# The first causal step of a hybrid attention kernel by halves of queries: its rows of maxima turned straight onto their partitions, and the second batch's statistics spread over the first chain

## The chip, the cores and the metric

The kernel runs on one core of one Trainium2 chip. The metric is the device time of one execution in microseconds (us); less is better.

## The reference, cut to what matters

One decoder-like layer on x of 2 batches x 1024 rows x 128 columns. Only stage A, the causal attention, is touched by the change.

```python
x = x + attn_a(layernorm(x))
x = x + ffn(layernorm(x))
x = x + attn_b(layernorm(x))
x = x + ffn(layernorm(x))

qkv = einsum('btc,oc->bto', x, W) + b
att = softmax(where(causal, q @ k.T / sqrt(8), -inf))
y = att @ v
```

## The kernel before, in words

Stage A is cut into `STEPS_A` = 8 steps, q = 0 to 7: for each of 2 batches four groups of `QUAD` = 4 heads. For each step a pair of stacks in SBUF (`qst`, `kst`, three of each, used in turn) holds queries and keys as three bf16 parts each in 72 rows, so that one bf16 matmul gives the fp32 product.

A step has three kinds of work on TensorE:

- **Maxima** (`maximum`, L1574; VectorE L941). 22 units `MAX_UNITS` = (tile of queries t, first head, heads): one unit each for t = 0 and 1, two each for t = 2 and 3, four each for t = 4 to 7. TensorE makes the scores of 128 queries against 128(t+1) keys, adds the causal mask by a matmul with the identity, and VectorE reduces them to the negated row maximum in `neg`. The results go through a ring of two slots of two PSUM banks (`RING`, `turn_free` L1504): unit k waits until unit k-2 is reduced.
- **Rows of maxima.** `split_maxima` (L955) splits `neg` into three bf16 parts (`nparts`), TensorE turns them (L1592), `copy_rows` (L967) copies them to `nT`, and SP sends them by three DMAs into rows 72 to 74 of `qst` (`load_rows`, L642), opposite to rows of ones in `kst`. So the score matmul of 75 rows gives score minus maximum.
- **Scores, exponentials, weights.** `PROB_UNITS`: 38 units; units 0 to 10 belong to the first half of queries (c = 0), 11 to 37 to the second. `score` (L1614) makes keys x queries in one of three banks, ScalarE takes the exponential (L1391), POOL masks the diagonal ones (L743), and `weigh` (L1635) multiplies by the values, group by group (12 groups, the first four of c = 0), into bank 7; `copy_out` (L1393) takes it.

**The order of the work** is laid out by hand. Each engine has a list of items with planned times, sorted once (`pe_order`, `dve_order`, `act_order`, `pool_order`, L243 to L289), and each engine runs its list strictly in order. `max_time(0, k)` spreads step 0's maxima over 20 to 41 of the plan by their widths; the scores of step q begin at `start_a(q)` = 47 + 30 q plus a table's offset; the maxima of step q+1 go among the scores of step q, and in step 0 the first five at 46.5. `FIRST_AT` (L222) gives the plan's times of the projections of batch 1 and of the turn of the quantised weight (`wq`) among step 0's maxima.

**The prologue.** VectorE makes mean and variance of batch 0 in two halves (L885 to L903), the chain of the first step's stacks follows (L924 to L933: bf16 parts of 96 x 512 in turns with ScalarE, sent by SP at L655 and L657), then batch 1's statistics (L923, L934 to L939). ScalarE has a fixed list ahead of its planned one (L1343 to L1382): the first chain's copies, batch 0's queries, keys and values and their parts, the root of batch 1's variances (L1370), the eight normalised row tiles of batch 1 (L1307), the cast of the quantised weight (L1361) and its copy (L1362), and then the same for batch 1. The first exponential stands behind it all. POOL makes constants (L684 to L700) and the last parts (L701 to L718); `first_low(1)` waits for step 0's parts of maxima (L724).

`keep_busy` (L1523) issues matmuls of 512 columns whose result nobody uses: one in front of each of step 0's maxima, six in front of the turn of step 0's rows (L1590), six in front of the first score (L1623).

Of the kernel before, what the change touches and what calls it, by code (L numbers as in the profile page):

```python
# [5 lines left out]
F32 = mybir.dt.float32  # L6
# [19 lines left out]
MROWS = ROWS + PARTS  # L26
COPIES = PARTS * QUAD * HD_A
# [34 lines left out]
PROB_SLOTS = NU // 2  # L62

# [152 lines left out]
def first_projections(lag):  # L216
# [5 lines left out]
FIRST_AT = [("v", (0, 0), 2.0), ("v", (0, 1), 3.5), ("wq", 0, 5.0), ("hT", (1, 0), 5.6), ("hT", (1, 1), 6.6), ("q", (1, 0), 8.0),  # L222
            ("q", (1, 1), 9.5), ("k", (1, 0), 11.0), ("k", (1, 1), 12.5), ("v", (1, 0), 14.0), ("v", (1, 1), 15.5)]
# [19 lines left out]
def pe_order():  # L243

    items = []
    for q in range(STEPS_A):
        items += [(max_time(q, k), "a", "max", (q, k)) for k in range(NM + 1)]
        items += [(score_time(q, u), "a", "score", (q, u)) for u in range(NU)]
        items += [(weigh_time(q, g), "a", "weigh", (q, g)) for g in range(NG)]
        items.append((gather_time(q), "a", "gather", (q, 0)))  # L250
    items += [(MAX_START + offset, "p", name, k) for name, k, offset in FIRST_AT]
    items += f_items("PE") + g_items(G_PE) + local_items(B_PE) + first_projections(0.0)
    return ordered(items)


def dve_order():

    items = []
    for q in range(STEPS_A):
        items += [(max_time(q, k) + 0.6, "a", "max", (q, k)) for k in range(NM)]  # L260
        items.append((max_time(q, NM - 1) + 0.65, "a", "parts", (q, 0)))
        items.append((max_time(q, NM) + 0.6, "a", "rows", (q, 0)))
        items.append((gather_time(q) + 0.6, "a", "divide", (q, 0)))
    items.append((STEP_START + 2.0, "a", "zero", (0, 0)))
# [14 lines left out]
def pool_order():  # L279
# [6 lines left out]
    items += [(STEP_START + 5.0 + 6.0 * k + 3.0 * i, "a", "bias", (i, k)) for i in range(BATCH) for k in range(4)]  # L286
# [14 lines left out]
for _what, _name, _at in PE_ORDER:  # L301
    if _what == "a" and _name in ("max", "gather"):
        COUNT[_name, _at] = len(COUNT)
        RING[_name, _at] = len(RING_KEYS)
# [27 lines left out]
for _key, _bank in ((("hT", 0, 0), 1), (("hT", 0, 1), 2), (("q", 0, 0), 4), (("q", 0, 1), 5), (("k", 0, 0), 6), (("k", 0, 1), 7),  # L332
                    (("v", 0, 0), 4), (("v", 0, 1), 5), (("wq",), 6), (("hT", 1, 0), 7), (("hT", 1, 1), 6), (("q", 1, 0), 4), (("q", 1, 1), 5),
                    (("k", 1, 0), 6), (("k", 1, 1), 7), (("v", 1, 0), 4), (("v", 1, 1), 5)):
# [85 lines left out]
def build(nc, x, w, b, norm_w, w_q, w_k, w_v, w_out, scorer_w, scorer_b, ffn_w, ffn_s, ffn_b, out):  # L420
# [3 lines left out]
    with ExitStack() as whole:  # L424
# [30 lines left out]
        nT = mem.new("nT", [QUAD * PARTS * TILES, 2, P], BF16)  # L455
        ainv = mem.new("ainv", [P, TILES, QUAD], F32)
# [95 lines left out]
        last_varied, last_rooted, kept_busy = sem("last_varied"), sem("last_rooted"), sem("kept_busy")  # L552
# [14 lines left out]
        biasr_made, wTr_copied, bcolr_copied, rep_ready = sem("biasr_made"), sem("wTr_copied"), sem("bcolr_copied"), sem("rep_ready")  # L567
        rep_full, rep_hi, rep_rest, rep_mid, rep_lo = ([sem(f"rep_{n}{side}") for side in "qk"] for n in ("full", "hi", "rest", "mid", "lo"))
# [52 lines left out]
        def _(sp):  # L621
# [4 lines left out]
            sp.wait_ge(onesb_made, 1)  # L626
            for i in range(STACKS):
# [31 lines left out]
            load_rows(0)  # L659
# [21 lines left out]
        def _(pool):  # L681
# [18 lines left out]
                               pattern=[[PICKED, 4]], channel_multiplier=-1).then_inc(strip_made, 1)  # L700
            def first_rest(i):  # L701
# [8 lines left out]
            def first_low(i):  # L710

                for side in range(2):
# [10 lines left out]

            pool.wait_ge(neg_chain, 4)  # L724
            first_low(1)
# [138 lines left out]
            for what, name, at in POOL_ORDER:  # L864
                if name == "mask":
                    mask(*at)
                elif name == "own":
# [13 lines left out]
        def _(dve):  # L881
# [37 lines left out]
            for k in range(2):  # L919
                first_moments(k, 0, range(HALF * k, HALF * (k + 1)))  # L920
                first_rows(k)
            dve.wait_ge(x_in[2], 16)
# [11 lines left out]
            chain(*[dve.bn_stats(raw[:, t], xs[:, 1, t]) for t in range(HALF, TILES)])  # L934
            chain(*[dve.bn_aggr(mv[:, 1, t], raw[:, t]) for t in range(TILES)])
            dve.tensor_scalar(root_t[:, 1], mv[:, 1, :, 1], 1e-5, None, ALU.add).then_inc(varied, 1)
            dve.wait_ge(rooted, 3)
            chain(dve.reciprocal(rstd[:, 1], root_t[:, 1]))
            dve.scalar_tensor_tensor(first_shift[:], mv[:, 1, :, 0], -1.0, rstd[:, 1], ALU.mult, ALU.mult).then_inc(inverted_first, 1)  # L939
# [15 lines left out]
            def split_maxima(q):  # L955

                dve.wait_ge(max_drained, COUNT["max", (q, NM - 1)] + 1)
                np_ = nparts[:, q % 2]
                dve.tensor_copy(np_[:, 0], neg[:, q % 2]).then_inc(neg_chain, 1)
                dve.wait_ge(neg_chain, q * 4 + 1)  # L960
                dve.tensor_tensor(nrest[:], neg[:, q % 2], np_[:, 0], ALU.subtract).then_inc(neg_chain, 1)
                dve.wait_ge(neg_chain, q * 4 + 2)
# [946 lines left out]
```

## Time and profile before

| | |
|---|---|
| median of 3 runs | 617.89 us (616.46 to 619.91) |
| the profiled execution | 614.38 us |
| its span, first to last instruction | 612.4 us |
| mean granted clock of TensorE in it | 0.973 |
| busy, share of the span: TensorE / VectorE / ScalarE / POOL | 92% / 72% / 66% / 39% |

The durations used below come from that one profiled execution. PE is TensorE, PEld its weight loads, DVE VectorE, ACT ScalarE, POOL GpSimd, SP the engine that issues most DMAs. A row of the order in time gives start in us, busy us, engine, line of the kernel, operation, output and inputs with shapes, the count of instructions merged, and in brackets the idle time before and what ended it. The granted clock is a share of 2.4 GHz.

### The profile page before, as it was taken

Reading aid. Unit: us, or ns where it says so; the run is one execution under the profiler, and the core shown is the slowest. Engines: PE = TensorE matmul, PEld = TensorE weight load, DVE = VectorE, ACT = ScalarE, POOL = GpSimd, SP = SyncE. Lnnn points to the kernel's source line nnn. Section 1 sums busy time; section 2 is a strip of 40 time slices with the busy share of each in tenths; the row PEclk is TensorE's granted clock in tenths of the full one; section 3 lists DMA queues with packets and bytes.
Section 4 is the critical chain, followed back from the end, with each engine's and each line's share of the span. In section 5 each row is a group of like instructions: output and inputs, shape, how many; then the busy total and the mean of one; then the engine's idle time right before and its main releaser. Section 6 shows DMA issues by size and latency. Waiting matters only on the chain.

```text
span 612.4 us, 13347 instructions
## 1 busy us (share of the span) xinstructions
PE 561.5 (92%) x4840; PEld 349.3 (57%) x4840; DVE 442.9 (72%) x1263; ACT 406.0 (66%) x902; POOL 240.6 (39%) x470
## 2 busy tenths in 40 slices
PE   6898999999999898999988999999999999999973
PEld 2453434444444343423556777687778778777753
DVE  5777678788789988868477768469936667567565
ACT  4862567676667675798465677766567777677762
POOL 2253525132232443515021856874234353352422
PEclk8898699999999999999998999999999999999988
DMA  3340504154504140000000000000000000000000
GB/s 106 90 60 23 66 3 65 17 88 138 71 20 61 26 56 3 2 1 2 2 2 1 2 2 2 1 2 2 2 1 2 2 19 2 2 19 2 1 19 17
DMA packets 14565, 15.27 MB, mean 25 GB/s; under 512 B 2878, under 2 KB 10049, under 8 KB 14501
## 3 DMA queue, kind: packets, MB, share of 16 engines
q1 hardware_dynamic: 13951, 14.17, 12.4%
q8 instruction: 38, 0.62, 0.4%
q10 hardware_dynamic: 550, 0.26, 0.2%
q14 instruction: 26, 0.21, 0.1%
HBM read 3.67 MB, written 1.05 MB: 8 GB/s over the span
## 4 chain that ended last, share of the span: by engine, by line
PE 64%; DVE 18%; ACT 10%; issue 4%; POOL 3%; DMA 1%; POOLq 0%; DVEq 0%; ACTq 0%
PE PS L1652 9%; PE PS L1608 8%; PE PS L1631 7%; PE PS L1762 6%; DVE neg L953 5%; PE PS L1784 5%; PE PS L1799 4%; PE PS L1831 4%; PE PS L1758 4%; PE PS L1840 3%; PE PS L1822 2%; ACT pr L1471 2%; PE PS L1611 2%; ACT probs L1391 2%; DVE sums L1177 1%
## 5 line engine op out<-in xcount | busy, mean ns | idle before, releaser
L1391 ACT ACTIVATE probs<-PS 128x512 f32<-128x512 f32 (+1 forms) x304 | 156.7, 579 | 86.8 <-PE PS L1631 86.2
L953 DVE TENSOR_REDUCE neg<-PS 128x1 f32<-128x640 f32 (+7 forms) x176 | 174.1, 1025 | 39.0 <-PE PS L1611 38.1
L743 POOL TENSOR_SCALAR_AFFINE_SELECT probs<-probs 128x128 f32<-128x128 f32 (+2 forms) x176 | 60.2, 347 | 146.2 <-ACT probs L1391 141.1
L1471 ACT ACTIVATE pr<-pr,nmin 128x160 f32<-128x160 f32 x256 | 88.0, 419 | 25.7 <-DVE nmin L1165 25.7
L1608 PE MATMUL PS<-kst,qst 72*128 72x512 bf16 (+3 forms) x384 | 99.0, 336 | 6.5 <-DVE neg L953 4.8
L1631 PE MATMUL PS<-qst,kst 75*128 75x512 bf16 (+3 forms) x384 | 97.4, 334 | 3.0 <-ACT probs L1391 2.6
L1165 DVE CUSTOM_DVE_ANT_0 pr<-PS,masks 128x160 f32<-128x160 f32 x256 | 65.0, 319 | 24.9 <-PE PS L1784 24.6
L1652 PE MATMUL PS<-probs,va 128*9 128x512 f32 (+3 forms) x768 | 75.0, 492 | 2.9 <-ACT oT L1405 2.8
L1177 DVE TENSOR_REDUCE sums<-pr 128x6 f32<-128x960 f32 (+1 forms) x48 | 49.9, 1040 | 36.9 <-ACT pr L1471 36.1
L1608 PEld LDWEIGHTS PS<-kst,qst 72*128 72x128 bf16 x384 | 34.1, 100 | 52.3 <-DVE neg L953 25.1
L861 POOL TENSOR_TENSOR pr<-pr,inv 128x768 f32<-128x768 f32 (+1 forms) x42 | 56.5, 1344 | 0.0
L1631 PEld LDWEIGHTS PS<-qst,kst 75*128 75x128 bf16 x384 | 32.6, 100 | 39.2 <-ACT probs L1391 25.4
L860 POOL TENSOR_TENSOR prg<-pr,inv 128x192 f32<-128x192 f32 (+1 forms) x42 | 20.3, 482 | 87.3 <-DVE inv L1179 87.1
L1611 PE MATMUL PS<-causal,identb 128*128 128x128 bf16 x256 | 53.6, 224 | 0.0
L1784 PE MATMUL PS<-kT,qT 64*128 64x160 f32 x512 | 45.0, 317 | 0.7 <-DVE vg L1136 0.7
L1450 ACT ACTIVATE pT<-PS 128x512 f32<-128x512 f32 x64 | 36.1, 594 | 12.6 <-PE PS L1799 12.6
L1799 PE MATMUL PS<-ident,pr 128*128 128x128 f32 x256 | 38.0, 285 | 3.7 <-ACT pgT L1447 3.0
L1784 PEld LDWEIGHTS PS<-kT,qT 64*128 64x128 f32 x512 | 37.3, 193 | 6.5 <-issue 5.6
L1831 PE MATMUL PS<-pT,vw 128*64 128x128 f32 x512 | 38.2, 282 | 0.2 <-ACT pT L1450 0.2
L1762 PE MATMUL PS<-hT,wq 128*128 128x128 f32 x256 | 36.9, 287 | 0.3 <-ACT probs L1391 0.3
L1840 PEld LDWEIGHTS PS<-wo,boT 128*128 128x128 f32 x256 | 30.8, 192 | 10.1 <-issue 6.6
L1611 PEld LDWEIGHTS PS<-causal,identb 128*128 128x128 bf16 x256 | 25.4, 99 | 18.8 <-issue 2.4
(212 smaller groups left out, 849.9 us busy)
## 6 DMA issues: line engine op xcount, KB each, us to landing
qst<-parts SPq DMA_DIRECT2D x63, 64.0 KB
kst<-parts SPq DMA_DIRECT2D x63, 64.0 KB
out_dram<-xs SPq DMA_DIRECT2D x3, 256.0 KB, 2.2
qst<-partsr SPq DMA_DIRECT2D x6, 96.0 KB
kst<-partsr SPq DMA_DIRECT2D x6, 96.0 KB
xs<-in_L_attn_a_x_dram SPq DMA_DIRECT2D x2, 256.0 KB, 3.5
xs<-in_L_attn_a_x_dram SPq DMA_DIRECT2D x1, 512.0 KB, 6.1
wk<-in_L_attn_b_w_k_dram SPq DMA_DIRECT2D x1, 512.0 KB, 5.2
```

What stands on the lines that cost most here:

```text
L953: dve.tensor_reduce(neg[:, q % 2, h0:h0 + nh, t], src, X, ALU.max, negate=True).then_inc(max_drained, 1)
L1165: ins = dve.tensor_tensor_reduce(pr[par][:, h0 + h], PS[:, slot + h % 2, KEYS * (h // 2):KEYS * (h // 2 + 1)], masks[at[0]][:, at[1]], 1.0 ...
L1391: act.activation(probs[:, at % PROB_SLOTS, 0:nh * wide], PS[:, SCORE_BANK[q, u], 0:nh * wide], ACT.Exp).then_inc(exped, 1)
L1471: ins = act.activation(pr[par][:, h], pr[par][:, h], ACT.Exp, bias=nmin[:, par, h:h + 1], scale=-1.0)
L1608: mm = pe.matmul(PS[:, bank, at:at + ws], qst[i][0:ROWS, h, P * t:P * (t + 1)], kst[i][0:ROWS, h, s0:s0 + ws], start=True, stop=not last_p ...
L1611: mm = pe.matmul(PS[:, bank, at + ws - P:at + ws], identb[:], causal[:], start=False, stop=True)
L1631: mm = pe.matmul(PS[:, bank, n * wide:(n + 1) * wide], kst[i][0:MROWS, h0 + n, P * j:P * (j + 1)], qst[i][0:MROWS, h0 + n, lo_:lo_ + wide] ...
L1652: mm = pe.matmul(PS[32 * h:32 * h + VCOLS, 7, lo_ - BANK * c:BANK], va[:, q // GROUPS, q % GROUPS, j, h], probs[:, s, (h % per) * wide:(h ...
L1762: mm = pe.matmul(bank[:, P * r:P * (r + 1)], (wq if name[0] == "q" else wk)[:, c:c + P], h, start=True, stop=True)
L1784: mm = pe.matmul(PS[:, slot + half, KEYS * k:KEYS * (k + 1)], qT[rows, par, h0 // 2 + k], kT[rows, par, h0 // 2 + k], start=True, stop=True)
L1799: mm = pe.transpose(bank[:, P * r:P * (r + 1)], src, ident[:])
L1831: mm = pe.matmul(out_of(s, g, r), vw[:, s % 2, 4 * g + r], pT[:, 4 * g + r], start=False, stop=True, skip_group_check=True)
```

## The change

Step 0 is done in two halves of queries (tiles 0 to 3, units 0 to 5 of the maxima; tiles 4 to 7). After the first half's maxima their parts are made (`nfirst`), TensorE turns them by sixteen small transposes, one for each head and tile, that write to PSUM partitions 96 to 98, and ScalarE copies them from there into partitions 96 to 98 of `qst[0]`: no DMA. Step 0's score matmuls take 99 rows; POOL sets partitions 64 to 95 of both stacks to zero first and 96 to 98 of `kst[0]` to one. The two turns are entries of the ring. The first half's scores and weighed groups move among the maxima. The projections of batch 1 move closer together, the turn of `wq` behind them, and its cast to the end of ScalarE's fixed list. Batch 1's statistics move in pieces into the first chain, their end behind the third maximum of VectorE's list. `first_low(1)` moves among the masks. The filler matmuls stay only in front of maxima 0 to 5. Steps 1 to 7 keep their way.

```diff
+FIRST_ROW = 96
+FIRST_HALF = [t for t, *_ in MAX_UNITS].index(TILES // 2)
+FIRST_SCORES = [PROB_GROUPS[g][0] for g, *_ in PROB_UNITS].index(1)
 def score_time(q, u):
+    if q == 0 and u < FIRST_SCORES:
+        return MAX_START + 13.0 + 0.6 * u
 def weigh_time(q, g):
+    if q == 0 and g < HALF:
+        return STEP_START - 7.0 + 2.0 * g
-FIRST_AT = [("v", (0, 0), 2.0), ("v", (0, 1), 3.5), ("wq", 0, 5.0), ("hT", (1, 0), 5.6), ("hT", (1, 1), 6.6), ("q", (1, 0), 8.0),
-            ("q", (1, 1), 9.5), ("k", (1, 0), 11.0), ("k", (1, 1), 12.5), ("v", (1, 0), 14.0), ("v", (1, 1), 15.5)]
+FIRST_AT = [("v", (0, 0), 2.0), ("v", (0, 1), 3.5), ("hT", (1, 0), 4.7), ("hT", (1, 1), 5.6), ("q", (1, 0), 6.6),
+            ("q", (1, 1), 7.6), ("k", (1, 0), 8.6), ("k", (1, 1), 9.6), ("v", (1, 0), 10.6), ("v", (1, 1), 11.6), ("wq", 0, 12.4)]
# pe_order
+    items += [(max_time(0, FIRST_HALF + 2) - 0.05, "a", "half", (0, 0)), (max_time(0, NM), "a", "half", (0, 1))]
# dve_order
+    items.append((max_time(0, FIRST_HALF - 1) + 0.65, "a", "parts", (0, 0)))
+    items.append((max_time(0, 2) + 0.65, "a", "second", (0, 0)))
+    items.append((MAX_START + 13.6, "a", "zero", (0, 0)))
# act_order
+    items.append((max_time(0, NM) + 0.5, "a", "half", (0, 1)))
# pool_order
+    items += [(STEP_START + 9.0 + 7.0 * side, "a", "low", (side,)) for side in range(2)]
...
# SP
             sp.wait_ge(onesb_made, 1)
+            sp.wait_ge(first_filled, 2)
...
             load(1)
-            load_rows(0)
             load(2)
# POOL, behind strip
+            for n, stack in enumerate((qst[0], kst[0])):
+                if n:
+                    pool.wait_ge(first_filled, n)
+                pool.memset(stack[64:FIRST_ROW].rearrange("p h s -> p (h s)").bitcast(F32), 0.0).then_inc(first_filled, 1)
+            pool.wait_ge(first_filled, 2)
+            pool.memset(kst[0][FIRST_ROW:FIRST_ROW + PARTS], 1.0).then_inc(first_filled, 1)
...
-            pool.wait_ge(neg_chain, 4)
-            first_low(1)
# VectorE
             dve.wait_ge(x_in[2], 16)
-            chain(*[dve.bn_stats(raw[:, t], xs[:, 1, t]) for t in range(HALF)])
+            second_stats(range(2))
...
-                for side in (k, 1 - k):
-                    rep_rests(side, k)
+                if k == 0:
+                    second_stats(range(2, 5))
+                else:
+                    chain(*[dve.bn_aggr(mv[:, 1, t], raw[:, t]) for t in range(TILES)])
+                rep_rests(k, k)
+                if k == 0:
+                    second_stats(range(5, TILES))
+                rep_rests(1 - k, k)
...
+            def second_rstd():
+                dve.tensor_scalar(root_t[:, 1], mv[:, 1, :, 1], 1e-5, None, ALU.add).then_inc(varied, 1)
+                dve.wait_ge(rooted, 3)
...
             def zero_outputs():
-                taken(dve, ("k", 1, 1))
-                dve.wait_ge(kept_busy, 1)
+                taken(dve, ("wq",))
# ScalarE
+            def take_first_rows(half):
+                r = RING["half", (0, half)]
+                act.wait_ge(first_turned_rows, half + 1)
+                for two in range(2):
+                    act.activation(qst[0][FIRST_ROW:FIRST_ROW + PARTS, 2 * two:2 * two + 2, BANK * half:BANK * (half + 1)],
+                                   PS[FIRST_ROW:FIRST_ROW + PARTS, 2 * (r % 2) + two, :].bitcast(BF16)..., ACT.Copy)
...
                 if i == 1:
-                    act.wait_ge(w64_in, 16)
-                    act.activation(wbf[:], w64[:, :, 0], ACT.Copy).then_inc(w_cast, 1)
-                    act.activation(wqT[:], ready(act, ("wq",))...)
                     for k in range(2):
                         first_turned(1, k)
+                    take_first_rows(0)
...
+                if i == 1:
+                    act.wait_ge(w64_in, 16)
+                    act.activation(wbf[:], w64[:, :, 0], ACT.Copy).then_inc(w_cast, 1)
+                    act.activation(wqT[:], ready(act, ("wq",))...)
# TensorE
+            def first_rows_of(half):
+                r = RING["half", (0, half)]
+                turn_free(r)
+                pe.wait_ge(neg_chain, 4 * half + 4)
+                for h in range(QUAD):
+                    for t in range(HALF):
+                        mm = pe.transpose(PS[FIRST_ROW:FIRST_ROW + PARTS, 2 * (r % 2) + h // 2, ...], nfirst[:, half, :, h, t], identb[:])
+                mm.then_inc(first_turned_rows, 1)
...
-                    if q == 0:
-                        pe.wait_ge(bank_taken[7], PROJECT_USES[7])
-                        keep_busy(6)
...
-                if q == 0:
+                if q == 0 and k < FIRST_HALF:
                     keep_busy(1, 2 * s)
...
+                rows = MROWS if q > 0 else FIRST_ROW + PARTS
                 if (q, u) == (0, 0):
-                    keep_busy(6).then_inc(kept_busy, 1)
+                    pe.wait_ge(first_filled, 3)
+                if q == 0 and u in (0, FIRST_SCORES):
+                    pe.wait_ge(first_rows, 2 if u == 0 else 4)
```

## Rows read from the trace of the kernel before

**Rows 1.** Busy us by stretch: length, PE, PEld, DVE, ACT, POOL, granted clock, DMA.

```profile
26.00:30.00 4.00, 4.00 (x20) 2.48 (x19) 2.10 (x4) 4.00 (x11) 1.68 (x2) 0.57 0.11 27
60.00:91.00 31.00, 29.70 (x187) 12.17 (x186) 21.25 (x26) 18.10 (x35) 11.29 (x26) 0.83 0.29 38
64.00:74.00 10.00, 10.00 (x41) 4.35 (x42) 5.29 (x7) 5.02 (x11) 7.00 (x14) 0.50 0.58 73
121.00:151.00 30.00, 29.71 (x247) 13.66 (x245) 24.56 (x31) 21.23 (x43) 9.01 (x26) 1.00 0.47 111
```

**Rows 2.** TensorE in order of time, steps 0 and 1 (scores L1631, weighed groups L1652).

```profile
60.22 0.57 PE L1631 MATMUL PS<-qst,kst 75*128 75x512 bf16 x1
...
68.86 1.06 PE L1631 MATMUL PS<-qst,kst 75*128 75x512 bf16 x2
...
92.43 0.60 PE L1631 MATMUL PS<-qst,kst 75*128 75x128 bf16 x5
...
100.52 0.59 PE L1631 MATMUL PS<-qst,kst 75*128 75x512 bf16 x2
...
101.68 1.04 PE L1652 MATMUL PS<-probs,va 128*9 128x512 f32 x8
...
104.94 1.48 PE L1652 MATMUL PS<-probs,va 128*9 128x384 f32 x24
...
121.61 0.60 PE L1631 MATMUL PS<-qst,kst 75*128 75x128 bf16 x5
```

**Rows 3.** VectorE in order of time: reductions of step 0, parts, reductions of step 1.

```profile
24.29 2.67 DVE L953 TENSOR_REDUCE neg<-PS 128x4 f32<-128x512 f32 x3
...
45.41 2.09 DVE L953 TENSOR_REDUCE neg<-PS 128x1 f32<-128x896 f32 x2 [0.51 <-PE PS L1611]
47.72 4.61 DVE L953 TENSOR_REDUCE neg<-PS 128x1 f32<-128x1024 f32 x4 [0.22 <-PE PS L1611]
...
53.02 0.19 DVE L965 TENSOR_TENSOR nparts<-nrest,nparts 128x32 bf16<-128x32 f32 x1
...
54.03 3.65 DVE L953 TENSOR_REDUCE neg<-PS 128x4 f32<-128x512 f32 x4 [0.25 <-PE PS L1611]
```

**Rows 4.** ScalarE in order of time: the fixed list and the first exponential.

```profile
20.23 1.24 ACT L1317 ACTIVATE qk<-PS,bcol 128x512 f32<-128x512 f32 x2
...
23.29 0.21 ACT L1266 ACTIVATE root_t<-root_t 128x8 f32<-128x8 f32 x1 [0.77 <-DVE root_t L936]
...
24.54 3.18 ACT L1307 ACTIVATE xn<-xs,first_shift,rstd 128x128 f32<-128x128 f32 x8
...
30.87 0.79 ACT L1339 ACTIVATE va<-PS 128x128 f32<-128x128 f32 x4 [0.42 <-PE PS L1545]
...
32.56 0.33 ACT L1361 ACTIVATE wbf<-w 128x128 bf16<-128x128 int32 x1
...
48.84 1.28 ACT L1391 ACT_TABLE_LOAD   x1
60.83 0.60 ACT L1391 ACTIVATE probs<-PS 128x512 f32<-128x512 f32 x1 [10.70 <-PE PS L1631]
```

**Rows 5.** TensorE in order of time: a pause, and the first projection of batch 1.

```profile
25.02 0.39 PE L1526 MATMUL PS<-causal,identb 128*128 128x512 bf16 x1 [2.86 <-DVE neg L953]
...
35.70 1.08 PE L1542 MATMUL PS<-ahT,wT 128*128 128x512 f32 x2
```

**Rows 6.** VectorE and POOL in order of time, at the start and at 336 us.

```profile
2.65 0.94 POOL L690 MEMSET onesb<- 3x1024 bf16 x1
...
8.41 0.17 DVE L895 TENSOR_SCALAR root_t<-mv 128x4 f32<-128x4 f32 x1
...
11.52 0.75 DVE L928 TENSOR_SCALAR qkr<-PS,bcolr 96x512 f32<-96x512 f32 x1 [0.56 <-PE PS L1565]
...
335.91 1.47 POOL L861 TENSOR_TENSOR pr<-pr,inv 128x768 f32<-128x768 f32 x1
...
336.21 1.19 DVE L1062 TENSOR_SCALAR root_t<-mv 128x8 f32<-128x8 f32 x1
```

More of the change, by code:

```diff
@@ L246, in pe_order @@
     for q in range(STEPS_A):
-        items += [(max_time(q, k), "a", "max", (q, k)) for k in range(NM + 1)]
+        items += [(max_time(q, k), "a", "max", (q, k)) for k in range(NM + 1 if q else NM)]
         items += [(score_time(q, u), "a", "score", (q, u)) for u in range(NU)]
@@ L303 @@
         COUNT[_name, _at] = len(COUNT)
+        RING[_name, _at] = len(RING_KEYS)
+        RING_KEYS.append((_name, _at))
+    elif _name == "half":
         RING[_name, _at] = len(RING_KEYS)
@@ L708, in first_rest, with first_low @@
                                            ALU.subtract).then_inc(rest_made[i][side], 1)
-            def first_low(i):
-                for side in range(2):
+            def first_low(i, sides=range(2)):
+                for side in sides:
                     for k in range(2):
@@ L866, in _ @@
                     mask(*at)
+                elif name == "low":
+                    first_low(1, at)
                 elif name == "own":
@@ L921, in _, with second_stats @@
                 first_rows(k)
+            def second_stats(ts):
+                chain(*[dve.bn_stats(raw[:, t], xs[:, 1, t]) for t in ts])
             dve.wait_ge(x_in[2], 16)
-            chain(*[dve.bn_stats(raw[:, t], xs[:, 1, t]) for t in range(HALF)])
+            second_stats(range(2))
             dve.wait_ge(bcolr_copied, 2)
@@ L929, in _ @@
                                   ALU.mult, ALU.add).then_inc(rep_full[0], 1)
-                for side in (k, 1 - k):
-                    rep_rests(side, k)
+                if k == 0:
[6 more added lines that the diff above has]
+                rep_rests(1 - k, k)
                 for side in (k, 1 - k):
                     rep_lows(side, k)
[L934 to L939, printed above, removed]
+            def second_rstd():
+                dve.tensor_scalar(root_t[:, 1], mv[:, 1, :, 1], 1e-5, None, ALU.add).then_inc(varied, 1)
+                dve.wait_ge(rooted, 3)
+                chain(dve.reciprocal(rstd[:, 1], root_t[:, 1]))
+                dve.scalar_tensor_tensor(first_shift[:], mv[:, 1, :, 0], -1.0, rstd[:, 1], ALU.mult, ALU.mult).then_inc(inverted_first, 1)
             def maximum(q, k):
@@ L1238, in _ @@
                 elif name == "parts":
-                    split_maxima(at[0])
+                    split_maxima(*at)
                 elif name == "rows":
                     copy_rows(at[0])
+                elif name == "second":
+                    second_rstd()
                 elif name == "zero":
@@ L1481, in _ @@
             for what, name, at in ACT_ORDER:
-                if what == "a":
+                if name == "half":
+                    take_first_rows(1)
+                elif what == "a":
                     (exponential if name == "exp" else copy_out)(*at)
@@ L1509, in turn_free @@
                         taken(pe, before)
+                    elif before[0] == "half":
+                        pe.wait_ge(first_rows, 2 * before[1][1] + 2)
                     else:
@@ L1587, in maximum @@
                 if k == NM:
[L1588 to L1591 removed]
+                    pe.wait_ge(neg_chain, q * 4 + 8)
                     pe.transpose(PS[0:96, 2 * s, 0:P // 2].bitcast(BF16),
@@ L1630, in score @@
                 for n in range(nh):
-                    mm = pe.matmul(PS[:, bank, n * wide:(n + 1) * wide], kst[i][0:MROWS, h0 + n, P * j:P * (j + 1)],
-                                   qst[i][0:MROWS, h0 + n, lo_:lo_ + wide], start=True, stop=True)
+                    mm = pe.matmul(PS[:, bank, n * wide:(n + 1) * wide], kst[i][0:rows, h0 + n, P * j:P * (j + 1)],
+                                   qst[i][0:rows, h0 + n, lo_:lo_ + wide], start=True, stop=True)
                 mm.then_inc(scored, 1)
@@ L1878, in _ @@
                     maximum(*at)
+                elif name == "half":
+                    first_rows_of(at[1])
                 elif name == "score":
```

61 lines of the change are left out of this document (37 added, 24 removed).

## The prediction, made before the changed kernel was run

> **What bounds the kernel now.** I read the busy shares by stretch first. In the full causal steps TensorE is busy 29.7 of 30 us at a granted clock of 1.00, and VectorE 24.6; step 0 (60 to 91 us) has the same 29.7 busy us on TensorE, but at 0.83, with ten of them at 0.50, which is 1.2 GHz [rows 1]. So from 60 us on the span is TensorE's list of work at whatever clock it is granted. Next, TensorE's rows in order of time: the first score stands at 60.22, score unit 11 (the first of the second half of queries) at 68.86, step 1's first at 92.4; a step later unit 11 stands at 100.52 and step 2 begins at 121.6 [rows 2]. From unit 11 to the next step that is 23.6 us in step 0 and 21.1 in step 1, so the slow clock costs 2.5 us there. Then VectorE: before 60 us it is the bound. Its reductions for step 0 run from 24.29 to 52.33, the parts of the maxima are ready at 53.2, and step 1's reductions begin at 54.03 [rows 3]. Last ScalarE: its prologue, all projections of both batches, is a fixed list in front of the first exponential and ends at 48.8; after it only the table load stands until 60.83 [rows 4]. So the wait that the change aims at is 53.2 to 60.2 us: rows turned, copied, sent by SP's queue, and six filler matmuls.
>
> **The change part by part, first without one effect that I add at the end.**
>
> *Statistics.* Six bn_stats (0.22 each) and eight bn_aggr (0.64 together) move into gaps in which VectorE waited for ScalarE's copies; the gaps were 0.83, 0.71 and 0.92 us, the pieces are 0.65, 0.65 and 0.64. I cost them at nothing. If a gap is 0.1 too short, that 0.1 is on the first chain. The first reduction then starts when its matmuls end, 21.3, not 24.29: 3.0 us early [rows 3]. But the rest of that work (variance, root, reciprocal, shift) now stands behind reductions 0, 1 and 2 (0.69, 1.23, 0.96), so ScalarE's root comes at 24.7 instead of 23.29, and everything on ScalarE after it is 1.4 us late: its list is in order, keys and the eight rows of batch 1 stand behind that root [rows 4]. Reductions 0 to 5 end at 28.8, the first half's parts at 29.7 (four small operations, 0.85, the last of which ends at 53.2 now [rows 3]).
>
> *TensorE's order.* I worked the planner's times out. Between the maxima 7 and 8 now stand q(1,0) and the first half's sixteen transposes; behind maximum 14 stands the turn of the quantised weight (wq), then scores 0 to 10 among maxima 15 to 21, one group of weights, the second half's transposes, three groups, then twelve maxima of step 1 ahead of score 11. Two waits follow. First, q(1,0) needs ScalarE's copy of hT(1,0). From its root to the end of its list for batch 0 ScalarE took 23.29 to 32.56, 0.42 of that a wait [rows 4], so now 24.7 + 8.85 = 33.55, and TensorE stands until 34.1. Reductions 6 and 7 are done by 31.8; VectorE idles. Then q(1,0) 0.9 [rows 5], the transposes 16 x 0.056 = 0.9 at 2.4 GHz and twice that at 1.2. A pause of 2.86 us at 25 us was followed by 26 to 30 us at 0.57 [rows 1, 5], and this one is 3.4, so I take the middle: 36.8.
>
> Second, wq. ScalarE now casts that weight only after its whole list for batch 1, and TensorE stops there in order. ScalarE's list: two copies of the rows, 1024 elements each. 512 elements took 0.60 [rows 4]; with a fixed part of 0.2 that is 1.0 each, bounds 0.6 (only fixed) and 1.2. That gives 38.8. Then queries, high, keys, high, middle, values, middle: batch 0's took 20.23 to 32.56, less the waits of 0.77 and 0.42, 0.11 for the root and 3.1 for the eight rows of batch 1 [rows 4], so 7.9, the cast 0.33, about 0.5 of waits for TensorE: 47.5. Turn and copy 0.5: 48.0. The table load of 1.28 [rows 4], hidden now, then stands in front of the first exponential: 49.3. In the meantime VectorE has finished reduction 14 and stands; it also waits for that same copy before it zeroes the output bank (0.48).
>
> *Rest of the maxima.* Reductions 15 to 21 from 48.4: six of them took 45.41 to 52.33 now, and one more of 1.1 and small waits make 8.2, so 56.6 against 52.33 [rows 3]. The eleven scores (2.1 us) and the first weighed group lie inside, in place of the filler matmuls taken out; their exponentials (5.5 us) end at about 55, on a ScalarE that stood idle. This part is hidden.
>
> *Start of step 1's maxima.* Parts 0.85, transposes 0.9, three weighed groups 1.42 that stand ahead in the order, the first maximum 0.46: reductions of step 1 begin at 60.3 instead of 54.03, 6.3 us later. The wait that went (rows by SP's queue and six filler matmuls, 53.8 to 60.2) did not stand in front of those reductions but beside the first five. The copies of the second half's rows (2.0) end at 60.4; step 1's second maximum shares their buffer and is on time. SP's queue loses three small issues, and its loads for step 2 wait for POOL's last subtractions, now among the masks; both are done by 66, needed at 80: nothing.
>
> *Score 11.* Twelve maxima stand ahead of it and the buffer holds two, so it comes when reduction 9 is done: 0.59 + 1.13 + 2 x 0.87 + 2 x 1.13 + 4 x 0.73 and 1.0 of gaps is 9.6, then 0.5: 70.4 against 68.86. That is 1.5 later. From there on the list is today's without the first half's weighed groups, 0.98 + 1.42 = 2.4 us [rows 2]. The slow clock I leave at today's 2.5 us. Sum: +1.5 - 2.4 = -0.9 us at step 1's start, and the steps behind it only shift.
>
> *The effect left out.* POOL now sets 32 partitions of two stacks to zero and three to one, right behind its constants, from 4.4 us. The nearest row is its 3x1024 memset, 0.94 us, so 2048 words 1.8, again 1.8, and 4096 elements 3.6: busy until about 12.0. VectorE's tensor_scalar on eight numbers, 0.17 alone, took 1.19 us from 336.21 on, and ended 0.02 after the POOL operation that ran beside it (335.91 + 1.47) [rows 6]. The same kind of operation stands twice on the first chain, at 8.41 and, for the first half, 3.0 us ahead of it. The first would wait from 5.4 to 6.2, the second, at 9.2 by then, to 12.0. Behind it stand 2.0 us of work up to the operation that now starts at 11.52 [rows 6], so that comes at 14.15: +2.6 us on the first chain, and so on all that follows. The row's POOL operation read memory and a memset doesn't, so the bounds are 0 and 2.6. I take 2.6, because the nearest row shows a hold to the very end. The Trainium skill (SBUF — State Buffer, Who interferes with whom) says that a VectorE operation in a 2-port mode and a GpSimd operation exclude each other, and that whichever is issued first keeps the shared pair of ports for its whole instruction; by that rule the sum has the 2.6, without it the sum is -0.9.
>
> **Sum.** -0.9 + 2.6 = +1.7 us: against the profiled execution's 614.4, 616.1. That execution is 3.5 us under the median of the runs, 617.9, so I forecast 619.6. Half a per cent, about what a measurement of this kernel can tell from no change, is 3.1 us.
>
> **The rivals.**
>
> *The memsets hold nobody* (0.30): -0.9 us, 617.0. For it: they write only. Against it: the row at 336.21 has a single input of eight numbers and was held all the same.
>
> *The clock stays low* (0.20), the one that ends slower. The fillers go from maxima 6 on and in front of the first scores, and from 60 to 70 us TensorE has only small maxima, 4.6 us of work in ten. Today it stayed at 0.50 from 64 to 74 us although it was busy all the time [rows 1]. If these ten us begin at score 11, they cost 5.2 instead of 2.5: +2.7, with the memsets +4.4, 622.3. It decides once more than seven us behind score 11 are at 1.2 GHz.
>
> *ScalarE is never kept waiting* (0.15): its list from the root to the cast is 19.7 us without waits, so wq is reached at 44.4 instead of 47.5. That is 3.1 us off the stall, -4.0 without the memsets, 613.9. Against it: q(1,0) cannot start ahead of its copy, and the transposes of the rows stand behind it. That the change does just what it says, the first half's scores beside the maxima with reductions unbroken, would need ScalarE's list to be over by 36 us; its length excludes that.
>
> **How the numbers follow.** The forecast has 0.35. 614.8 and 621.0 are the half per cent. Faster: most of the third rival and the low tail of the first, 0.19. Slower: most of the second and the high tail of the forecast, 0.25. The range takes in all the cases and leaves out their ends: 613.2 to 622.8.
>
> **What would show it.** On VectorE: first reduction of step 0 near 21.3 (23.9 if held), small operations near 5.4 and 8.4 of over 0.5 us, a stop of over 2 us between reductions 7 and 8 and another between 14 and 15, last reduction of step 0 past 55, step 1's first near 60 (62.9 if held). On TensorE: wq after 46, score 11 past 69. If the reductions of step 0 run through and end by 50, or wq is not waited for, the forecast is wrong. If step 1 starts over 3 us early, it is wrong whatever the cause.

## The result and the profile after

The changed kernel takes 633.64 us (median of 4 runs, 632.54 to 635.79) against 618.88 for the kernel before beside it: ratio 1.0249, 95% interval 1.0205 to 1.0292. It is slower, by 15 us where the prediction allowed 5. The profiled execution took 633.6 us, its span is 631.7 and its mean granted clock 0.939 (before: 614.38, 612.4 and 0.973). So the two profiles stand 19.3 us apart, 4.5 of it because that execution of the kernel before was a quick one. Ratios leave out runs over 1.5% above the fastest of their kernel (none here, five of twelve with the weighed groups behind, four of twelve of the kernel before with spread statistics and fillers, and one of the kernel before of 2950 us beside the runs with step 0's fillers only); medians are of all runs.

One row repeats in every causal step, VectorE's cast that begins the parts of the maxima. It dates each step:

| start of the cast, us | step 1 | 2 | 3 | 4 | 5 | 6 | 7 |
|---|---|---|---|---|---|---|---|
| before | 86.09 | 115.62 | 144.34 | 173.05 | 202.45 | 237.06 | 270.18 |
| changed | 99.71 | 129.64 | 158.36 | 187.06 | 216.47 | 254.50 | 287.61 |
| difference | 13.6 | 14.0 | 14.0 | 14.0 | 14.0 | 17.4 | 17.4 |

Of the 19.3 us, 13.6 are lost ahead of 100 us, 3.4 between steps 5 and 6, and 1.9 behind the table. The order in time of VectorE and POOL in the changed kernel shows the first place, to be read against [rows 6]:

```profile
4.45 1.80 POOL L728 MEMSET qst<- 32x2048 f32 x1
6.30 1.80 POOL L728 MEMSET kst<- 32x2048 f32 x1
8.16 3.54 POOL L730 MEMSET kst<- 3x4096 bf16 x1
```

```profile
5.64 0.64 DVE L926 TENSOR_SCALAR root_t<-mv 128x4 f32<-128x4 f32 x1
6.55 0.18 DVE L932 RECIPROCAL rstd<-root_t 128x4 f32<-128x4 f32 x1 [0.27 <-ACT root_t L1313]
6.76 5.09 DVE L934 TENSOR_SCALAR xn<-xs,mv,rstd 128x128 f32<-128x128 f32 x4
...
13.07 0.17 DVE L926 TENSOR_SCALAR root_t<-mv 128x4 f32<-128x4 f32 x1
...
16.18 0.75 DVE L962 TENSOR_SCALAR qkr<-PS,bcolr 96x512 f32<-96x512 f32 x1 [0.95 <-PE PS L1626]
```

The four normalising operations take 5.09 us instead of 1.12 and end at 11.85, 0.15 after POOL's last memset. The first operation of the chain's next part comes at 16.18 instead of 11.52: +4.66.

VectorE through step 0, to be read against [rows 3] (in brackets the idle time before a row and what ended it):

```profile
34.74 1.55 DVE L993 TENSOR_REDUCE neg<-PS 128x1 f32<-128x640 f32 x2 [0.76 <-PE PS L1681]
43.27 0.82 DVE L993 TENSOR_REDUCE neg<-PS 128x1 f32<-128x640 f32 x1 [6.98 <-PE PS L1681]
```

```profile
63.28 1.22 DVE L993 TENSOR_REDUCE neg<-PS 128x1 f32<-128x1024 f32 x1 [0.16 <-PE PS L1681]
64.54 0.23 DVE L1005 CAST nfirst<-neg 128x16 bf16<-128x16 f32 x1
64.81 1.08 DVE L1007 TENSOR_TENSOR nrestf<-neg,nfirst 128x16 f32<-128x16 f32 x1
65.92 0.65 DVE L1009 CAST nfirst<-nrestf 128x16 bf16<-128x16 f32 x1
66.59 0.65 DVE L1011 TENSOR_TENSOR nfirst<-nrestf,nfirst 128x16 bf16<-128x16 f32 x1
71.79 6.68 DVE L993 TENSOR_REDUCE neg<-PS 128x4 f32<-128x512 f32 x7 [4.55 <-PE PS L1681]
```

Three things are to be seen: a stop of 7 us between reductions 7 and 8, four tiny operations that take 2.7 us where the same four took 0.17 or 0.18 each in the first half, and 4.55 us of rest before step 1's first reduction. POOL's order in time explains the second: the low parts of batch 1 run beside them, and the three long rows end at 65.89, 66.57 and 67.24, each 0.03 to 0.06 us after a POOL operation (65.85, 66.51 and 67.21, the two from 65.81 on taken as equal).

```profile
63.59 2.26 POOL L749 TENSOR_TENSOR parts<-rest,parts 128x512 bf16<-128x512 f32 x2
65.81 1.40 POOL L762 TENSOR_TENSOR xs<-xs,bv 128x256 f32<-128x256 f32 x2
```

TensorE and ScalarE at the two waits of TensorE's order:

```profile
38.61 2.07 PE L1603 MATMUL PS<-ahT,wT 128*128 128x512 f32 x2 [3.58 <-ACT ahT L1368]
40.62 1.87 PE L1643 MATMUL PS<-identb,nfirst 128*3 128x128 bf16 x16
```

```profile
42.52 1.92 ACT L1362 ACTIVATE qst<-PS 3x1024 bf16<-3x1024 bf16 x2 [3.48 <-PE PS L1643]
...
52.21 0.37 ACT L1438 ACTIVATE wbf<-w 128x128 bf16<-128x128 int32 x1
...
53.20 1.28 ACT L1448 ACT_TABLE_LOAD   x1
54.50 2.13 ACT L1448 ACTIVATE probs<-PS 128x512 f32<-128x512 f32 x4
```

Last the stretches, columns as in [rows 1]:

```profile
56.00:68.00 12.00, 9.68 (x42) 4.21 (x41) 9.28 (x10) 4.05 (x9) 7.58 (x14) 0.50 0.58 71
...
72.00:76.00 4.00, 2.91 (x22) 1.27 (x19) 4.00 (x5) 0.00 (x0) 0.00 (x0) 1.00 0.00 0
76.00:80.00 4.00, 2.72 (x13) 0.97 (x12) 3.81 (x5) 0.00 (x0) 0.00 (x0) 0.65 0.00 0
80.00:92.00 12.00, 11.91 (x42) 4.89 (x44) 8.72 (x10) 5.63 (x11) 0.00 (x0) 0.50 0.01 1
121.00:151.00 30.00, 29.71 (x243) 13.52 (x240) 23.87 (x30) 21.20 (x43) 8.24 (x23) 1.00 0.27 48
```

TensorE is at 1.2 GHz from 56 to 68 and from 80 to 92 us, the latter through the very rows that bound step 0, and back at 2.4 GHz in the full steps.

### The profile page after: what moved, and what is told of

The parts are those of the page before. It is cut to its first block, busy times and chain, and to the rows that moved or that the text cites. A ratio compares the mean times of both kernels' runs of the same rounds, so it can differ in the third digit from the quotient of the medians.

```text
span 631.7 us, 13363 instructions
## 1 busy us (share of the span) xinstructions
PE 572.4 (91%) x4843; PEld 354.8 (56%) x4843; DVE 450.3 (71%) x1266; ACT 410.2 (65%) x906; POOL 247.0 (39%) x473
## 4 chain that ended last, share of the span: by engine, by line
PE 62%; DVE 18%; ACT 11%; issue 4%; POOL 3%; DMA 1%; POOLq 0%; DVEq 0%; ACTq 0%
PE PS L1724 9%; PE PS L1678 8%; PE PS L1703 8%; PE PS L1834 6%; DVE neg L993 6%; PE PS L1856 5%; PE PS L1871 4%; PE PS L1903 4%; PE PS L1830 4%; PE PS L1912 3%; PE PS L1894 2%; ACT pr L1528 2%; PE PS L1681 2%; DVE sums L1222 1%; PE PS L1739 1%
## 5 line engine op out<-in xcount | busy, mean ns | idle before, releaser
L1678 PE MATMUL PS<-kst,qst 72*128 72x512 bf16 (+3 forms) x384 | 104.6, 353 | 7.5 <-DVE neg L993 5.1
L1703 PE MATMUL PS<-qst,kst 75*128 75x512 bf16 (+7 forms) x384 | 101.6, 347 | 2.6 <-ACT probs L1448 2.3
L1724 PE MATMUL PS<-probs,va 128*9 128x512 f32 (+3 forms) x768 | 78.3, 510 | 3.1 <-ACT oT L1462 2.3
L1703 PEld LDWEIGHTS PS<-qst,kst 75*128 75x128 bf16 (+1 forms) x384 | 33.8, 103 | 39.7 <-ACT probs L1448 25.2
L1856 PE MATMUL PS<-kT,qT 64*128 64x160 f32 x512 | 43.4, 309 | 0.7 <-DVE vg L1181 0.7
L1856 PEld LDWEIGHTS PS<-kT,qT 64*128 64x128 f32 x512 | 35.8, 186 | 6.6 <-issue 5.6
L1912 PEld LDWEIGHTS PS<-wo,boT 128*128 128x128 f32 x256 | 30.8, 192 | 10.1 <-issue 6.6
```

Of the source, the lines that this page charges most:

```text
L1678: mm = pe.matmul(PS[:, bank, at:at + ws], qst[i][0:ROWS, h, P * t:P * (t + 1)], kst[i][0:ROWS, h, s0:s0 + ws], start=True, stop=not last_p ...
L1703: mm = pe.matmul(PS[:, bank, n * wide:(n + 1) * wide], kst[i][0:rows, h0 + n, P * j:P * (j + 1)], qst[i][0:rows, h0 + n, lo_:lo_ + wide], ...
L1724: mm = pe.matmul(PS[32 * h:32 * h + VCOLS, 7, lo_ - BANK * c:BANK], va[:, q // GROUPS, q % GROUPS, j, h], probs[:, s, (h % per) * wide:(h ...
L1856: mm = pe.matmul(PS[:, slot + half, KEYS * k:KEYS * (k + 1)], qT[rows, par, h0 // 2 + k], kT[rows, par, h0 // 2 + k], start=True, stop=True)
```

## The experiments

Three marks are used for all: S1 and S2, the casts that begin the two halves' parts in step 0, and P, the cast of step 1's. Two identical first chains can differ by 1.9 us between executions (one product of 96 x 512 took 1.96 us in one and 3.7 in another), so the distances S1-S2 and S2-P say more than the times. They differ too where the code ahead of the second mark is the same: S1-S2 by 3.2 us between the changed kernel and the run with the low parts late, by 2.0 between the two runs with fillers in the changed kernel, and S2-P by 1.1 between two executions of the kernel with all repairs. "The four repairs" are the edits of the first, fourth, fifth and sixth run together. Where a ratio is given, it is against the kernel before on the same chip.

**Memsets late.** POOL's memsets wait for VectorE's eight normalised tiles, and the loads wait for them (the cut part of the edit clears the keys' stack first and sends the rows of ones behind the first loads).

```diff
             pool.wait_ge(strip_made, 3)
+            pool.wait_ge(normed, 2)
...
+                    if part == 2:
+                        sp.wait_ge(first_filled, 2)
```

> The changed kernel, with POOL's three memsets moved behind both halves of batch 0's normalised rows, so that none runs beside VectorE's tensor_scalars of the first chain. Theory (the memsets hold the shared ports): the four xn operations take 1.12 us again instead of 5.09, the first reduction of step 0 begins near 21.5 instead of 26.2, and the time falls by 4.7 us, from 633.6 to about 629. Rival (the first chain is late for another reason, or its delay is absorbed further on): less than 1.5 us. The restr operations with two inputs now run beside a memset; by the theory that costs nothing, since the memset reads nothing.

```profile
6.57 1.11 DVE L937 TENSOR_SCALAR xn<-xs,mv,rstd 128x128 f32<-128x128 f32 x4
...
12.03 0.75 DVE L965 TENSOR_SCALAR qkr<-PS,bcolr 96x512 f32<-96x512 f32 x1 [0.95 <-PE PS L1629]
...
13.64 0.69 DVE L944 TENSOR_TENSOR restr<-qkr,partsr 96x512 f32<-96x512 f32 x1 [0.28 <-ACT partsr L1342]
```

Normalising takes 1.11 us again, the first reduction starts at 22.07 instead of 26.21, S2 comes 3.9 us earlier, S1 and P 4.1 and 4.2 (P 95.50). The memsets now run from 10.81 to 18.03, beside other VectorE operations, and hold none of them: the tensor_scalar that reads PSUM takes 0.75 and the subtraction with two inputs 0.69, as without a memset beside them. 630.53 us, ratio 1.0213 (1.0159 to 1.0267); its interval overlaps that of the changed kernel, so the rows show the gain and not the whole time.

**The memsets alone**, in the kernel before.

```diff
+            for n, stack in enumerate((qst[0], kst[0])):
+                pool.memset(stack[64:96].rearrange("p h s -> p (h s)").bitcast(F32), 0.0)...
+            pool.memset(kst[0][96:96 + PARTS], 1.0)...
+            sp.wait_ge(first_filled, 2)
```

> The kernel before, with the same three memsets at the same place and the same wait of SP, and nothing else. Theory (the memsets alone explain the late first chain): first reduction at 29.0 instead of 24.3, time up by 4.7 us, to about 1.0075 of before. Rival (the delay comes from the statistics put into the gaps of the first chain): less than 1 us.

```profile
6.76 5.09 DVE L914 TENSOR_SCALAR xn<-xs,mv,rstd 128x128 f32<-128x128 f32 x4
```

The same 5.09 us. The first reduction is 4.8 us late, P only 2.6 (88.69): from 50 to 75 us the clock was granted at 0.88 instead of 0.73. 621.97 us, ratio 1.0086 (1.0049 to 1.0122).

**The quantised weight early**: its cast, turn and copy at their old places.

```diff
-... ("v", (1, 1), 11.6), ("wq", 0, 12.4)]
+... ("v", (0, 1), 3.5), ("wq", 0, 4.65), ("hT", (1, 0), 4.7), ...
```

> The changed kernel, with the cast, turn and copy of the quantised weight where the kernel before has them, and the output bank zeroed without waiting for them. Theory (the stop at wq is ScalarE's list, and hides another behind it): TensorE no longer stops at wq, but at score 3, which needs the first exponential, and that still stands behind all of ScalarE's list; reductions 15 and 16 come up to 3 us earlier, the last of step 0 about 1.5 to 2 us earlier, and the time falls by 1.5 to 2.5 us. Rival (wq itself is what costs): 4 us or more.

No gain, where I had expected 1.5 to 2.5 us: 633.42 us, ratio 1.0261 (1.0219 to 1.0302). The stop only moved forward: VectorE stands 8.28 us before reduction 5 at 39.96, since TensorE now waits in order for ScalarE's cast there. What is late is ScalarE's list, wherever TensorE meets it.

**Fillers in front of every maximum** of step 0 and of the first twelve of step 1.

```diff
-                if q == 0 and k < FIRST_HALF:
+                if q == 0 or (q == 1 and k < 12):
                     keep_busy(1, 2 * s)
```

> The changed kernel, with a filler matmul in front of every maximum of step 0 and of the first twelve of step 1. Theory (what the fillers gave was the clock): the granted clock from 52 to 71 and from 78 to 94 us, 0.50 for the most part, goes up to near 1.00 for most of it; TensorE's work from score 11 to step 1 shrinks from 24.0 to about 21 us, the transposes and weighed groups in front of step 1's maxima by 2 us, in all 5 to 8 us less, about 627. Rival (the clock falls whatever fills the gaps, because the stops come from ScalarE): no change within 1 us.

625.15 us, ratio 1.0137 (1.0096 to 1.0178), although it does more work: S2-P 30.45 us instead of 35.17, granted clock 0.93 from 50 to 75 us and 1.00 from 75 to 100, where it was 0.66 and 0.66.

**Low parts late.**

```diff
                 elif name == "low":
+                    pool.wait_ge(neg_chain, 8)
```

> The changed kernel, with POOL's four low parts of the second batch held until the second split has ended. If the split took 2.7 us (three instructions of 1.08, 0.65 and 0.65) because POOL wrote low parts beside it, it takes 0.85 here, and step 1 and all behind it come 1.9 us earlier: 631.8 against 633.6. If the three instructions are slow of themselves, or if the transposes behind them wait for something else, nothing moves.

```profile
61.32 0.17 DVE L1006 CAST nfirst<-neg 128x16 bf16<-128x16 f32 x1
61.53 0.17 DVE L1008 TENSOR_TENSOR nrestf<-neg,nfirst 128x16 f32<-128x16 f32 x1
61.74 0.17 DVE L1010 CAST nfirst<-nrestf 128x16 bf16<-128x16 f32 x1
61.95 0.17 DVE L1012 TENSOR_TENSOR nfirst<-nrestf,nfirst 128x16 bf16<-128x16 f32 x1
```

The four operations take 0.17 each, the split 0.8 us instead of 2.7. 631.45 us, ratio 1.0212 (1.0169 to 1.0254), which does not tell 2 us from nothing; the rows do. By chance this execution also ran at 1.00 from 46 to 62 us, with the same code ahead of S2: S1-S2 took 28.12 us instead of 31.37. Of these 3.2 us, 0.5 stand ahead of reduction 15 (53.42 instead of 53.90) and 2.7 in reductions 15 to 21. That prices the slow clock there.

**Another order on TensorE**: transposes of the first half and maximum 8 ahead of q(1,0), weighed groups and step 1's first maximum ahead of the second half's transposes.

```diff
-("q", (1, 0), 6.6)
+("q", (1, 0), 7.55)
-... (max_time(0, NM), "a", "half", (0, 1))]
+... (max_time(1, 0) + 0.01, "a", "half", (0, 1))]
-        return STEP_START - 7.0 + 2.0 * g
+        return STEP_START - 7.0 + 0.2 * g
```

> The changed kernel with another order on TensorE: the first half's transposes and maximum 8 ahead of q(1,0), the three weighed groups and step 1's first maximum ahead of the second half's transposes. If the 7.0 us stop between reductions 7 and 8 is q(1,0)'s wait for ScalarE and the transposes behind it, it shrinks to some 3 us, and the idle 4.6 us before step 1's first reduction to about 2: together 4 to 6 us earlier at step 1, some 628.5. Rival: TensorE is at 1.2 GHz there and ScalarE's list holds the first exponential at 54.5 us all the same, so that what is won at reduction 8 is lost before reduction 16: 2 us at most.

630.27 us, ratio 1.0197 (1.0153 to 1.0241). The stop is 0.86 before reduction 8 and 4.51 before 9; the zeroing of the output bank, which waits for the end of ScalarE's list, comes at 50.85 instead of 53.36. P came at 94.98, 4.7 us earlier, within the 4 to 6 expected; of the whole, 5 had been expected and the median is 3.4 less.

**The statistics alone**, in the kernel before.

```diff
+                if k == 0:
+                    second_stats(range(2, 5))
+                else:
+                    chain(*[dve.bn_aggr(mv[:, 1, t], raw[:, t]) for t in range(TILES)])
```

> The kernel before with only the third part of the change, the second batch's statistics in the gaps of the first chain and its reciprocal behind reduction 2. As predicted, the first reduction starts 3.0 us earlier (21.3) and the root of the second batch comes late, which ScalarE's list hands on: within 1 us of the kernel before at every later mark, 617 to 618. Rival: the slow clock falls on more of step 0, since TensorE rests longer for the second batch, and it is 2 to 4 us slower.

616.32 us, ratio 0.9963 (0.9922 to 1.0003). The first reduction starts at 21.72, the step 0 cast at 55.30 instead of 52.37, P at 84.27 instead of 86.09.

**All four repairs together.**

> The changed kernel with four repairs at once: the memsets late (measured alone at 4.2 us at every mark), the low parts late (1.9 expected), the order on TensorE of the other run (4 expected), and fillers in front of every maximum of step 0 (5.0 measured alone at step 1's parts). If the causes add, step 1's parts come at 99.7 - 4.2 - 1.9 - 4 - 5 = 84.6, ahead of the 86.1 of the kernel before, and the whole at about 617. If the fillers eat what the others give, since each takes 0.25 us of TensorE that is no longer waiting, some 620 to 622.

612.42 us, ratio 0.9929 (0.9878 to 0.9979): faster than both kernels. S1-S2 26.13, S2-P 26.37, P at 81.19. The gain on the kernel before is under 1%. I had expected P at 84.6 and 617 us; the expectation names the fillers of step 0 only, the edit has those of step 1 too. Stretches of this kernel:

```profile
64.00:82.00 18.00, 17.06 (x105) 6.26 (x104) 16.86 (x20) 9.46 (x18) 1.09 (x3) 1.00 0.01 1
```

Five runs then took one part out of it, or moved one.

```diff
# all but the order: the changed kernel's order on TensorE
# all but the fillers: fillers in front of step 0's maxima 0 to 5 only
# all but the statistics:
-            second_stats(range(2))
+            second_stats(range(HALF))
# weighed groups behind the second half's transposes:
-        return STEP_START - 7.0 + 0.2 * g
+        return STEP_START - 0.485 + 0.01 * g
# fillers of step 0 only:
-                if q == 0 or (q == 1 and k < 12):
+                if q == 0:
```

> The kernel with all four repairs (612.4), less the new order on TensorE. The order alone moved the changed kernel from 633.6 to 630.3. If stops and clock add, 615 to 616 here, step 1's parts some 3 us behind 81.2. If the order matters only where nothing else holds, less than 1 us: alone, its last reduction came no earlier (61.8) than in the run without it (61.3).

> The kernel with all four repairs, less the added fillers. With them the granted clock was 1.00 from 0 to 200 us. If the clock is a cause of its own, it falls to 0.7 to 0.9 between 25 and 100 us here and step 1's parts come 4 to 6 us later than 81.2: 617 to 619. If the clock only followed from the stops that the other repairs took away, it stays above 0.95 and the time is within 1 us of 612.4, or less, since 28 fillers of 0.2 us are gone.

> The kernel with all four repairs, less the spread of the second batch's statistics: they stand where the kernel before had them. Alone it was worth 0.9963 [0.9922, 1.0003] and 1.8 us at step 1's parts (84.3 against 86.1). If it adds, 614.5 here and step 1's parts near 83. As I had predicted it (nothing), 612.4.

> The kernel with all four repairs, with the first half's four weighed groups behind the second half's transposes instead of ahead of them. In the run with the repairs the four groups took 2.27 us of TensorE between maximum 21 and step 1's first, and step 1's second reduction waited for ScalarE's copy of the rows, which ended at 59.5. If that is what is late now, the copy ends 1.5 to 2 us earlier and so does all behind it: 611. If VectorE's reductions, 9.6 us from the first to the ninth, only begin earlier and then wait for the twelve maxima's ring, nothing.

> The kernel with all four repairs, with fillers in front of step 0's maxima only. With none added its ratio was 1.0095, with both places 0.9929. If step 0's are what counts, 0.993 to 0.996 (615 to 616); if step 1's, above 1.003.

And the fillers of step 0 alone in the changed kernel:

> The changed kernel with the filler in front of each of step 0's maxima back, as in the kernel before, and none in front of step 1's. If the fillers that the change took out are the cause of the slow clock, most of the gain of the run with fillers in both places (633.6 to 625.2) is there: 626 to 627, and the clock over 0.9 from 50 to 75 us. If step 1's twelve small maxima without fillers are the cause, the clock still falls behind step 0: 631 to 633.

| kernel | S1-S2 | S2-P | median, us | ratio |
|---|---|---|---|---|
| changed | 31.37 | 35.17 | 633.64 | 1.0249 (1.0205 to 1.0292) |
| changed, fillers in both steps | 29.35 | 30.45 | 625.15 | 1.0137 (1.0096 to 1.0178) |
| changed, fillers of step 0 only | 31.36 | 36.17 | 631.07 | 1.0218 (1.0167 to 1.0269) |
| changed, memsets late | 31.63 | 34.84 | 630.53 | 1.0213 (1.0159 to 1.0267) |
| changed, low parts late | 28.12 | 33.42 | 631.45 | 1.0212 (1.0169 to 1.0254) |
| changed, other order | 28.58 | 33.19 | 630.27 | 1.0197 (1.0153 to 1.0241) |
| four repairs | 26.13 | 26.37 | 612.42 | 0.9929 (0.9878 to 0.9979) |
| without the order | 29.27 | 27.04 | 618.01 | 0.9982 (0.9949 to 1.0016) |
| without added fillers | 28.79 | 32.94 | 623.87 | 1.0095 (1.0059 to 1.0131) |
| fillers of step 0 only | 26.09 | 32.12 | 619.39 | 1.0026 (0.9990 to 1.0063) |
| without the statistics | 26.09 | 26.36 | 615.74 | 0.9967 (0.9933 to 1.0000) |
| weighed groups behind | 26.12 | 27.11 | 615.98 | 0.9913 (0.9866 to 0.9960) |

The order is worth 3.1 us between S1 and S2, a part of which may be the clock (0.77 from 33 to 38 us without the order, 1.00 with it). The fillers split in two: those of step 0 give 2.7 us there (28.79 to 26.09), those of step 1 give 5.8 behind it (32.12 to 26.37). The 2.7 rests on one execution without fillers; the 5.8 shows in the changed kernel as well (36.17 against 30.45). My expectation for the changed kernel with step 0's fillers alone, 626 to 627, was wrong: 631.07, the other branch; the clock from 75 to 100 us was 0.59. Between S1 and S2 these fillers gave nothing in that execution (31.36 against 31.37), and 2.0 us in the one with fillers in both steps, whose code is the same up to S2; the first ran at 0.50 from 38 to 44 us and 0.60 from 54 to 58, the second at 0.72 and 1.00. Other sizes were missed as well: without the order I had expected 615 to 616 us and P 3 us later, and it came 5.7 later at 86.87, 1.9 of it in the first chain; without added fillers 617 to 619; and 1.0026 for step 0's fillers alone lies between my two branches. The stretch of the kernel with fillers of step 0 only, beside the one above:

```profile
64.00:82.00 18.00, 17.17 (x60) 6.26 (x59) 13.24 (x14) 6.13 (x11) 0.67 (x1) 0.50 0.04 4
```

60 matmuls at 1.2 GHz against 105 at 2.4 GHz in the same 18 us, of mixed widths. Both rows say "busy 17 us": the slow clock hides in the count, not in the busy time. The weighed groups behind gave nothing: the copy of the rows ended 4.0 us after S2 instead of 4.7, but P did not follow. Without the spread of the statistics S1 came at 34.44 instead of 28.69 and P at 86.89 instead of 81.19, 5.7 us later where I had expected 2; the distances of the table hide that, as all of it lies ahead of S1. It is one execution, which ran at 0.81 from 25 to 50 us where the other ran at 1.00. The median is 3.3 us higher, and the ratios' intervals overlap, here and alone.

**The halves taken away, the rest kept**: the kernel before with spread statistics and a filler in front of step 1's first five maxima, five rounds beside the four repairs once more.

```diff
-                if q == 0:
+                if q == 0 or (q == 1 and k < 5):
                     keep_busy(1, 2 * s)
```

> The kernel before with the spread statistics and a filler in front of each of step 1's first five maxima too, which stand ahead of the first score there; no halves. If the halves are worth nothing of themselves, this is as fast as the kernel with all four repairs: 0.992 or less. If they take the wait for the rows of maxima off the path, it stays near the 0.9963 of the statistics alone, and step 1's parts near 84 against 81.2.

> The kernel with all four repairs again, five rounds beside the run above: 0.9929 before, so 0.990 to 0.996. If it and the run above have the same ratio, the halves give nothing; if it is lower by 0.003 or more, they do.

613.86 us, ratio 0.9945 (0.9905 to 0.9985), against 612.82 us, ratio 0.9947 (0.9917 to 0.9977). The two can't be told apart: either ratio is known to 0.3 or 0.4%, some 2 us. In the one profiled execution of each, the kernel with the halves has P at 82.33 and the other at 83.90. So once its costs are gone, doing step 0 by halves gives at most some 3 us beyond what two small edits give the kernel before, and none that the whole time shows. Of the two edits the fillers moved P by 0.4 us only (83.90 against 84.27 with the statistics alone).

## Why the prediction was wrong

**The mechanism of the two waits was right.** Taking the first chain's delay as it came, +4.66, the prediction's own dates give q(1,0) at 38.8 (came at 38.61), the end of the weight's cast 52.2 (52.58), the first exponential 54.0 (54.50). ScalarE's list, two stops on VectorE and twelve maxima ahead of score 11 (10.2 us from step 1's first reduction, 10.1 forecast) were as put. The rest up to P, 13.6 us where +1.7 was forecast, is five terms mis-sized:

- **The effect left out: 4.66 instead of 2.6 (2.1 us).** I took only the two additions of 1e-5 as held. The normalising operations of the same kind and engine, between them, were held as well, to the end of the last memset. My upper bound of 2.6 was too low because I let them run free between the two. That a memset, which reads nothing, holds VectorE is shown by the two memset runs. By the Trainium skill (SBUF — State Buffer, Who interferes with whom) a tensor_scalar in a 2-port mode is excluded by a GpSimd operation that was issued first; the trace agrees, with 5.09 us for 1.12.
- **Reductions 15 to 21 (3.2 us).** 56.6 + 4.66 makes 61.3, S2 came at 64.54: reduction 15 began 0.8 us later than put (53.90), and the seven took 10.6 us for 8.2. In the run at full clock they took 7.9 and S2 came at 61.32. So the term is the clock, which I had costed only in the first half's transposes and behind score 11.
- **"Parts 0.85" (1.8 us).** I moved POOL's low parts among the masks and costed them on SP's queue alone, not against VectorE, which needed 2.7 us beside them. The run with them held back removed it.
- **Start of step 1's maxima: 4.55 instead of 2.85 (1.7 us)**: the transposes took 1.87 us for 0.9 and the weighed groups 2.1 for 1.42, both begun at half clock.
- **"The slow clock I leave at today's 2.5 us" (2.9 us).** From score 11 to P the kernel before took 17.2 us, this one 17.7 with 2.4 us less work. My second rival named it, with 2.7 us as its price and seven slow us as its condition; it was about twelve (82 to 94). I gave it 0.20. What I had against myself stood in its own text: only 4.6 us of work in ten. The run pair with and without step 1's fillers shows it to be a cause, not an accident.

These make 11.7; with the forecast 1.7 that is 13.4 of 13.6. The Trainium skill (TensorE: Matmul & The Clock Gate, A second HAM failure mode: psum-queue depth-cycling) tells of a kernel in which short rests between groups of matmuls that go round PSUM banks made the clock swing between its levels. The trace agrees on the fall: while step 1's twelve early maxima waited in turn for the ring's two slots, the granted clock went from 1.00 (72 to 76 us) to 0.65 (76 to 80), with TensorE busy 2.9 and 2.7 us of 4. It then stayed at 0.50 from 80 to 92 us, through dense work.

**The statistics at nothing** stands for their cost: alone in the kernel before they left the first reduction at 21.72 for the 21.3 forecast. What they gain is another matter, 1.8 us at P there and 5.7 in the kernel with the repairs; the miss goes the other way. The first rival (memsets hold nobody) and the third (ScalarE never waits) fell.

**What stays open.** The step from 14.0 to 17.4 us between steps 5 and 6 comes with a granted clock of 0.74 from 220 to 240 us. That interval took 34.6 us in the kernel before and in four of the others, and 36 to 41 in the rest; the kernel with four repairs took 36.2 in one execution and 40.9 in another. So it differs between executions of one kernel. But it took 38.03 or 38.04 in the changed kernel and in all four of its variants without added fillers, and 36.17 and 34.60 in the two with them, so these 3.4 us may belong to the change; no run settles it. The 1.9 us behind step 7 were not traced. Why the clock of step 0's second half was full in one execution of nearly the same code and half in another, without fillers and with them, is open too.

## What to carry to other kernels

Where the bound engine's clock can fall, a stretch is to be costed twice, by its rows at either level, as soon as a change thins the work ahead of it; and a filler is worth most where the work is thin, not where it stood before. Any POOL operation, a memset too, is to be laid beside VectorE's list in time, and every VectorE operation in its shadow looked at, not only the kind that the nearest row shows; the same memsets held nothing where they ran beside other operations. Before work is rearranged to take a wait away, the cheap remedies should be tried alone: here they gave 0.5% too, without the rearrangement.

## What the runs showed that I had not expected

A memset of 3 partitions x 4096 bf16 took 3.54 us and one of 32 x 2048 f32 1.80, 0.86 and 0.88 ns for each element of one partition, though type and number of partitions differ. Sixteen transposes of 3 columns took 1.87 us at 1.2 GHz and 1.06 at 2.4. Adding 28 matmuls of 512 columns whose result nobody reads made the kernel with the other three repairs some 10 us faster (ratios 1.0095 and 0.9929).
